# Left factors by VectorE shuffles, earlier layer-1 loads and chunks contracted in pairs in a three-layer feature-interaction kernel

## The edit

- Nine units (all four of layer 2 of A, three of B, two of C) get their replicas by VectorE's stream shuffle, one shuffle of 128x256 a tile, out of x_rep; the layout of x_rep is changed so that each group of 32 partitions holds the rows that its 64 partitions need. The selection matmuls, the split of x into three bf16 parts and ScalarE's copies out of PSUM are gone.
- Layer-1 left factors of B are loaded too; x_rep of B, C and D is loaded in four pieces. ScalarE's queue issues the stores and x_rep loads of B and C. The other loads stand in a new order, with seven replica units; small weights are packed into fewer loads.
- All but six accumulations are over 256 columns at once, in one half of the partitions, and alternate tile by tile with those of another chunk. PSUM banks, buffers (10 and 5 product slots for 4 and 3) and the order of products and contractions are new; GpSimd has 10 products for 12.
- No dummy matmuls stand ahead of the first selection; two stand behind layer 1 of A.

Cut to its core; in the orders of the loads, of ScalarE, VectorE and TensorE the removed lines are left out, as they stand in the kernel above. keep_right, subtract_high, split_low, split_high, split_middle, copy_fill and fill are removed.

```diff
+DVE_SLOTS, POOL_SLOTS = 10, 5
+
+
+SHUFFLED = [unit(2, A_, 1), unit(2, A_, 3), unit(2, A_, 2), unit(2, A_, 0), unit(2, B_, 0), unit(2, B_, 1), unit(2, B_, 2), unit(2, C_, 0), unit(2, C_, 3)]
+
+
+BY_HALVES = [(1, A_), (1, B_), (1, C_), (1, D_), (2, A_), (3, D_)]
+
+
+FIRST_BANK = {A_: 0, B_: 1, C_: 2, D_: 3}
+ACC_BANK = {(2, A_): 4, (3, D_): FIRST_BANK[D_], (3, A_): 5, (2, B_): 5, (2, C_): 6, (3, B_): 6, (3, C_): 7, (2, D_): 7}
+RIGHT_BANK = {(2, A_): 4, (0, C_): FIRST_BANK[C_], (0, D_): FIRST_BANK[D_]}
+
+TAKES_OVER = {(2, B_): (1, A_), (2, C_): (1, B_), (2, D_): (1, C_), (3, D_): (1, D_)}
+for c in range(CHUNKS):
+    ACC_BANK[1, c] = RIGHT_BANK[1, c] = FIRST_BANK[c]
+for x in ((2, B_), (2, C_), (2, D_)):
+    RIGHT_BANK[x] = RIGHT_BANK[TAKES_OVER[x]]
+FROM_SBUF = [(0, A_), (0, B_)]
+KEPT = [(1, A_), (1, C_), (2, B_), (2, C_)]
+SUMS12 = [(1, A_), (1, C_), (1, B_), (2, A_), (1, D_), (2, D_), (2, B_), (2, C_)]
+FILL_BANKS = (2, 3, 5, 6)
+TURN_BANK = 7
+TOWER1_BANKS = (4, 5, 0, 6)
+TOWER2_BANK, TOWER3_BANK = 7, 1
+WARM_UPS = (0, 2, 3)
...
-            if at_layer2 in FILLED:
-                eng.wait_ge(s_copy, copied(at_layer2))
+            if unit_of(x) in SHUFFLED:
+                eng.wait_ge(s_shuffled[x[1]], shuffled(x))
             else:
-                eng.wait_ge(s_loaded[at_layer2], 16 * 2)
+                eng.wait_ge(s_loaded[unit_of(x)], 16 * 2)
 
         def wait_x_rep(eng, c):
-            eng.wait_ge(s_xrep[c], 1 if c in (A_, B_) else 16)
+            eng.wait_ge(s_xrep[c], 1 if c == A_ else 16 * GROUPS)
...
+        def store(eng, c):
+
+            eng.wait_ge(s_gathered[c], 16 * CHUNK_GATHERS)
+            for k in range(2):
+                by_group = x_dram[c, k * M:(k + 1) * M, :].rearrange("m (g n) -> g m n", g=GROUPS)
+                eng.dma_start(by_group, x4[c][:]).then_inc(s_stored[c], 16)
+
+        def load_rep(eng, c):
+
+            eng.wait_ge(s_stored[c], 16 * 2)
+            for q in range(GROUPS):
+                first = q // 2 * T2
+                eng.dma_start(x_rep[c][q * M:(q + 1) * M, :], x_dram[c, first:first + M, :]).then_inc(s_xrep[c], 16)
+
...
-                    first = x_dram[c, 1 + q:1 + q + M, :]
+                    first = x_dram[c, q // 2 * T2 + 1 + q:q // 2 * T2 + 1 + q + M, :]
                     shifts = bass.AP(first.tensor, first.offset, [[CH, M], [GROUPS * CH, SHIFT_TILES], [1, CH]])
                     sp.dma_start(left1[c][q * M:(q + 1) * M, :, :], shifts).then_inc(s_left1[c], 16)
...
...
+            sp.dma_start(early_sb[:], early).then_inc(s_early, 16)
+            sp.dma_start(w2_sb[:], w2).then_inc(s_w[2], 16)
             sp.wait_ge(s_gathered[A_], 16 * CHUNK_GATHERS)
             sp.dma_start(w1_sb[:], w1).then_inc(s_w[1], 16)
+            load_left1(B_)
             load_left1(C_)
+            store(sp, D_)
+            load(C_, 1)
+            load_left1(D_)
             load(B_, 3)
+            load_rep(sp, D_)
+            load(D_, 3)
+            load(C_, 2)
+            load(D_, 2)
+            load(D_, 1)
+            load(D_, 0)
+            sp.dma_start(tower_sb[:], tower).then_inc(s_wt, 16)
+            sp.dma_start(wt1b_sb[:], wt1b).then_inc(s_wt, 16)
             sp.dma_start(sums3_ctx[H:, :], ctx_t).then_inc(s_wt, 16)
...
+            def evacuate(layer, c):
+
+                wait_accumulated(act, layer, c)
+                if (layer, c) in TAKES_OVER:
+                    wait_unread(act, *TAKES_OVER[layer, c])
+                if (layer, c) in KEPT:
+                    to, ready = xk[layer, c][:], s_xk[layer, c]
                 else:
-                    act.wait_ge(s_fill, FILLED.index(x) + 1)
-                nc.scalar.activation(x_bc[x[1]][:, tiles(x), :], two_banks(FILL_BANK[x]), ACT.Copy).then_inc(s_copy, 1)
-
-            def evacuate_half(layer, c, h, to, ready):
-                for q in range(2):
-                    nc.scalar.activation(to[q * H:(q + 1) * H, half(h)], acc(layer, c, h), ACT.Relu).then_inc(ready, 1)
-
-            def evacuate(layer, c, free=None):
-
-                wait_accumulated(act, layer, c)
-                if free:
-                    act.wait_ge(*free)
-                for h in range(2):
-                    if (layer, c) in IN_SBUF:
-                        evacuate_half(layer, c, h, xk[layer, c][:], s_xk[layer, c])
-                    else:
-                        evacuate_half(layer, c, h, right_psum(layer, c), s_right[layer, c])
+                    to, ready = right_psum(layer, c), s_right[layer, c]
+                for h in range(2 if (layer, c) in BY_HALVES else 1):
+                    columns = half(h) if (layer, c) in BY_HALVES else slice(0, CH)
+                    for q in range(2):
+                        nc.scalar.activation(to[q * H:(q + 1) * H, columns], acc(layer, c, h), ACT.Relu
+                                             ).then_inc(ready, 1)
+
+            def copy_kept(layer, c):
+
+                wait_kept(act, layer, c)
+                nc.scalar.activation(right_psum(layer, c), xk[layer, c][:], ACT.Copy).then_inc(s_right[layer, c], 1)
...
...
+            store(act, B_)
+            load_rep(act, B_)
+            store(act, C_)
+            load_rep(act, C_)
+            x_to_psum(C_)
             square(B_)
+            evacuate(1, A_)
+            copy_kept(1, A_)
+            square(C_)
             evacuate(1, B_)
+            evacuate(1, C_)
+            copy_kept(1, C_)
+            evacuate(2, A_)
             square(D_)
+            evacuate(1, D_)
+            evacuate(2, B_)
+            copy_kept(2, B_)
+            evacuate(2, C_)
+            copy_kept(2, C_)
+            evacuate(2, D_)
             evacuate3(B_)
             evacuate3(C_)
+            evacuate3(A_)
             evacuate3(D_)
...
+            def shuffle(x):
+                c = x[1]
+                assert SHUFFLED[len(spread_now)] == x
+                spread_now.append(x)
+                wait_x_rep(dve, c)
+                for t in range(x[2], x[2] + x[3]):
+                    nc.vector.stream_shuffle(x_bc[c][:, t, :], x_rep[c][:], [t] * M).then_inc(s_shuffled[c], 1)
...
+            shuffle(unit(2, A_, 1))
+            shuffle(unit(2, A_, 3))
+            shuffle(unit(2, A_, 2))
+            shuffle(unit(2, A_, 0))
+            shuffle(unit(2, B_, 0))
+            shuffle(unit(2, B_, 1))
+            shuffle(unit(2, B_, 2))
+            shuffle(unit(2, C_, 0))
+            multiply(unit(1, C_, 0))
+            multiply(unit(2, A_, 1))
+            multiply(unit(2, B_, 0))
+            multiply(unit(2, A_, 3))
             sum_dims(1, A_)
...
+            multiply(unit(2, C_, 1))
+            sum_dims(1, C_)
+            multiply(unit(2, B_, 2))
+            shuffle(unit(2, C_, 3))
+            multiply(unit(2, B_, 1))
+            multiply(unit(3, A_, 2))
+            multiply(unit(3, A_, 1))
+            multiply(unit(2, B_, 3))
             sum_dims(1, B_)
+            multiply(unit(2, D_, 3))
+            multiply(unit(2, D_, 2))
+            multiply(unit(3, A_, 3))
+            sum_dims(2, A_)
+            multiply(unit(2, D_, 1))
+            multiply(unit(3, B_, 3))
             multiply(unit(3, A_, 0))
+            multiply(unit(3, C_, 2))
+            multiply((2, D_, 0, 2))
+            multiply((2, D_, 2, 2))
+            sum_dims(1, D_)
+            multiply((3, C_, 4, 2))
+            multiply((3, C_, 6, 2))
+            multiply(unit(3, C_, 0))
             multiply(unit(3, B_, 0))
+            multiply(unit(3, D_, 0))
+            multiply(unit(3, D_, 2))
+            sum_dims(2, D_)
             sum_dims(2, B_)
             sum_dims(2, C_)
+            multiply(unit(3, D_, 3))
+            multiply(unit(3, D_, 1))
             sum_all3(A_)
+            sum_all3(C_)
             sum_all3(B_)
+            assert made == DVE_PRODUCTS and summed_now == SUMS12 and spread_now == SHUFFLED
...
             def contract(layer, c, w, z_tile, first, last):
+                if (layer, c) not in BY_HALVES:
+                    return nc.tensor.matmul(acc(layer, c, 0), w, z_tile, start=first, stop=last)
                 for h in range(2):
                     mm = nc.tensor.matmul(acc(layer, c, h), w, z_tile[:, half(h)], start=first, stop=last)
                 return mm
...
+            def accumulate_pair(lower, upper):
+
+                lower = [(x, j) for x in lower for j in range(x[3])]
+                upper = [(x, j) for x in upper for j in range(x[3])]
+                for k in range(UNIT):
+                    contract_tile(*lower[k])
+                    contract_tile(*upper[k])
...
             keep_warm(WARM_UPS[0], banks[:, TURN_BANK, :])
...
+            pe.wait_ge(s_early, 16)
+            turn()
+            fill1()
             pe.wait_ge(s_folded, 2)
             start_layer1(A_)
+            accumulate(*FIRST_TILES)
+            keep_warm(WARM_UPS[1], banks[:, TURN_BANK, :])
             start_layer1(B_)
+            accumulate(unit(1, B_, 0))
```

(195 more changed lines are left out.)

307 lines of the change are left out of this document (66 added, 241 removed).

## The program it belongs to

```python
# e: (512, 32 features, 16), gathered from 32 tables; weights are shared
xk = x0
for W in (W0, W1, W2):                       # W: 32 x hk x 64
    xk = relu(einsum('bmd,bhd,mhk->bkd', x0, xk, W))
    outs.append(sum(xk, axis=2))
z = concatenate(outs, axis=1).reshape(512, -1)
h = relu(concatenate([z, dense_ctx], axis=1) @ W_top1 + b_top1)
h = relu(h @ W_top2 + b_top2)
y = h @ W_top3
```

## The kernel as it stood

| | |
|---|---|
| time, median of 3 runs | 88.44 us (88.03 to 88.58) |
| profiled execution: its own time | 87.91 us |
| its span, slowest core (all cores) | 86.1 us (80.6 to 86.1) |
| PE, PEld busy | 63.7 us (74%), 49.5 us (57%) |
| DVE busy | 40.1 us (47%) |
| ACT, POOL busy | 21.2 us (25%), 44.0 us (51%) |
| DMA packets | 6186, 10.65 MB |

### One profiled run, no edit

How to read it: one execution, slowest core, us unless ns; L and a number is a source line. 1 busy time by engine, 2 the same in 40 slices (tenths; PEclk the granted TensorE clock), 3 DMA queues, 4 the chain that set the end, 5 groups by cost and what they waited for, 6 DMA issues and landing times.

```text
span 86.1 us, 1959 instructions; the slowest of 8 cores (80.6 to 86.1 us)
## 1 busy us (share of the span) xinstructions
PE 63.7 (74%) x706; PEld 49.5 (57%) x706; DVE 40.1 (47%) x61; ACT 21.2 (25%) x59; POOL 44.0 (51%) x33
## 2 busy tenths in 40 slices
PE   1999997279900499989939912099978994999881
PEld 0334473147600276859929901099968993998460
DVE  2002033240002978866995560595963937801340
ACT  3300042000002690894710006106320024010120
POOL 0187787787730000299999100073488599980000
PEclk9999999855597556999999999555899999999996
DMA  0883063114898048579999999999940000000000
GB/s 3 187 211 88 8 158 97 8 22 120 184 231 225 20 128 166 113 261 268 249 245 212 207 210 237 236 241 224 213 133 20 4 0 0 8 0 0 0 8 0
DMA packets 6186, 10.65 MB, mean 124 GB/s; under 512 B 2031, under 2 KB 3952, under 8 KB 6176
## 3 DMA queue, kind: packets, MB, share of 16 engines
q1 hardware_dynamic: 5664, 10.38, 51.4%
q0 software_dynamic: 512, 0.13, 2.0%
HBM read 10.35 MB, written 0.16 MB: 122 GB/s over the span
## 4 chain that ended last, share of the span: by engine, by line
issue 27%; PE 26%; SPq 21%; DMA 17%; DVE 4%; ACT 1%; DVEq 0%; ACTq 0%
PE banks L640 22%; DMA left<-x_dram 14%; SPq L291 9%; SPq L284 5%; DMA x_dram<-x 3%; DVE z L498 3%; SPq L271 3%; PE banks L675 2%; SPq L275 1%; PE banks L755 1%; PE banks L670 1%; ACT banks L387 1%; SPq L297 1%; SPq L298 0%; SPq L296 0%
## 5 line engine op out<-in xcount | busy, mean ns | idle before, releaser
L348 POOL TENSOR_TENSOR zp<-x_bc,xk 128x1024 f32<-128x1024 f32 x12 | 28.1, 2366 | 24.6 <-ACT xk L387 11.7
L640 PE MATMUL banks<-z,w_sb 128*64 128x128 f32 x384 | 28.0, 296 | 9.1 <-DVE z L498 6.4
L640 PEld LDWEIGHTS banks<-z,w_sb 128*64 128x64 f32 x384 | 23.8, 149 | 11.9 <-issue 11.8
L498 DVE TENSOR_TENSOR z<-x_bc,banks 128x1024 f32<-128x1024 f32 x15 | 17.7, 1216 | 5.1 <-PE banks L640 4.1
L338 POOL DMA_INDIRECT x<-table_dram,rows x16 | 15.5, 971 | 5.5 <-issue 4.6
L640 PE MATMUL banks<-zp,w_sb 128*64 128x128 f32 x192 | 13.3, 282 | 0.0
L640 PEld LDWEIGHTS banks<-zp,w_sb 128*64 128x64 f32 x192 | 11.8, 144 | 0.2 <-issue 0.2
L613 PE MATMUL banks<-idle 128*128 128x512 bf16 x36 | 10.2, 451 | 1.9 <-DVE idle L529 1.9
L387 ACT ACTIVATE banks<-banks 64x128 f32<-64x128 f32 x24 | 6.0, 249 | 12.8 <-PE banks L640 12.3
L640 PE MATMUL banks<-squares,w_sb 32*64 32x128 f32 x16 | 2.0, 325 | 8.7 <-ACT squares L367 8.7
L613 PEld LDWEIGHTS banks<-idle 128*128 128x128 bf16 x36 | 3.9, 113 | 7.4 <-issue 4.8
(11 more groups left out here) (43 smaller groups left out, 32.4 us busy)
## 6 DMA issues: line engine op xcount, KB each, us to landing
x_bc<-x_dram SPq DMA_DIRECT2D x22, 256.0 KB, 9.0
w_sb<-w_dram SPq DMA_DIRECT2D x2, 512.0 KB, 6.7
left<-x_dram SPq DMA_DIRECT2D x8, 128.0 KB, 6.1
wt_sb<-wt_dram SPq DMA_DIRECT2D x1, 512.0 KB
sel_sb<-sel_dram SPq DMA_DIRECT2D x1, 384.0 KB
group_turn_sb<-group_turn_dram SPq DMA_DIRECT2D x1, 322.0 KB, 3.1
x<-table_dram,rows POOLq DMA_INDIRECT x16
x_rep<-x_dram SPq DMA_DIRECT2D x2, 128.0 KB
```

The source lines that it names most:

```text
L348: nc.gpsimd.tensor_tensor(z_slot(x), x_bc[c][:, tiles(x), :], xk[layer - 1, c][:].unsqueeze(1).broadcast_to([P, UNIT, CH]), ALU.mult).then ...
L498: nc.vector.tensor_tensor(z_slot(x), left, right.unsqueeze(1).broadcast_to([P, x[3], CH]), ALU.mult).then_inc(s_z, 1)
L640: mm = nc.tensor.matmul(acc(layer, c, h), w, z_tile[:, half(h)], start=first, stop=last)
```

## Forecast, written ahead of the run

Loads and VectorE, rather than TensorE alone, were taken to bound the kernel. Contractions ending at 70 to 72 us plus a 5.8 us tail gave a span of 77 to 78, eight under 86.1; off 88.44, 80.0 us, range 76.0 to 85.5.

## On the chip

Faster: a run takes 6.6% less time than it did.

The changed kernel takes 82.18 us (median of 10 runs, 81.69 to 83.66), against 87.9 us (87.28 to 88.58) for the kernel before in the runs beside it: ratio 0.934, 95% interval 0.929 to 0.939. The forecast was 80.0 us, 76.0 to 85.5.

The account below looks back on a forecast made before the run.

Parts of the forecast that it names:

- fewer loads and an earlier place: Load queue: seven units loaded instead of eleven, and the last chunk's left factors near the front of the queue.
- by about 38 us, and that stall gone: Chunk D's layer-1 left factors: there by about 38 us instead of 54.6, ending the chain's 11.93 us wait for them.
- Shuffles: VectorE: 36 shuffles of 256 columns at 0.33 us, some 12 us, 11 of them ahead of the first unit product.
- Start of the steady stretch: VectorE: shuffles run from near 17.5 us to near 30 us, where unit products begin; first product before at 28.6 us.
- End of the products and of the contractions: VectorE's work ends at 68 us against 74.3 before; TensorE's contractions at 70 to 72 us against 80.3.
- the 5.8 us it was: Tail from the last contraction to the end of the span: unchanged at 5.8 us.
- The sum: End of contractions plus tail: span 77 to 78 us, eight under 86.1; eight off 88.44 us gives 80.
- Pairing chunks: TensorE: pairing keeps both halves of the array in use and halves the instructions, counted as nothing to 1 us.
- The rival of the forecast: Shuffles take 0.7 us each, first selections run at half clock; steady stretch 14 us late, 91 us; slower given 0.07.

Follow-up runs that it names:

- a variant as fast as the changed kernel: Changed kernel with the two units of each pair contracted one after the other instead of tile by tile; 82.6 us.

## Afterwards

### Why the prediction was right, with the tail mis-sized

The forecast was 80.0 us in a range of 76.0 to 85.5, faster; measured were 82.18 us, 5.8 us under the kernel before.

**The main cause is that four replica units of 512 KB less are loaded, so that the other loads are issued sooner and wait less, and chunk D can start its layer 1 11.4 us earlier (43.4 for 54.8 us).** Of the nine units whose replicas VectorE now makes by shuffles, four (two of B, two of C) were loaded before; this takes the loaded units from eleven to seven. With these four loaded again, and nothing else undone, the kernel took 91.5 us: D's layer 1 started at 50.4 us, the first unit product 3.0 us later, and the whole gain was lost although VectorE had 16 shuffles less. Most of D's delay there is one of issue: its x_rep (the copy of its rows that layer 1 multiplies) went out 5.1 us later, in part because SyncE waits for a small store of C's rows that landed in 7.25 instead of 2.48 us. The prediction had this mechanism, fewer loads and an earlier place, and not the waits of the issuing engine. Of the 11.4 us between the landing of D's last load in the two kernels, 7.3 are that it is issued earlier (35.33 for 42.66 us) and 4.1 that it is under way for 7.84 instead of 11.93 us.

**D's place in the order is part of it, about 3.5 us of the 5.8.** The changed kernel with D's loads behind three replica units of B and C took 85.8 us, 3.5 more than a variant as fast as the changed kernel on the same chip: D's layer 1 started at 46.2 us. In the kernel before, D's loads moved ahead of C's replicas cost 1.7 us. That does not show that order is worth nothing there: SyncE stood still for 5.3 us until D's store had landed, C's first replica was issued 9 us later (44.1 for 35.1 us), and VectorE's products kept their old order. The prediction named volume and place together and did not part them. The two do not add up to the gain: taking back the volume alone cost 9.5 us, more than the whole.

**D's factors "by about 38 us, and that stall gone": half right.** The left factors were issued by 32.5 us and no load of left factors took over 5.7 us, so they were there by about 38. The forecast did not look at D's x_rep, which the new order puts behind them: GpSimd waited 2.97 us for it, to 43.2 us, and TensorE stood idle 2.09 us, where it had been 2.76. The stall shrank and did not go.

**Shuffles: right.** I took 0.33 us each from neighbouring operations, 12 us for 36; they start 0.34 us apart, each 0.44 us long. By the Trainium skill's page "VectorE: DVE Perf Modes", section "The perf-mode tier table", a shuffle of 2048 elements takes about 2400 ns; scaled to 256 that is an estimate of 0.3 us, and the trace is a little above it.

**Start of the steady stretch: 30 us forecast, 31.8 measured.** The shuffles were priced as one run; between them VectorE waits 2.52 us for B's x_rep and 1.59 us for C's, less what the earlier start at 16.4 us gives back.

**End of the products and of the contractions: right.** 68 us forecast and 69.6 measured for VectorE's last product; 70 to 72 us forecast and 71.7 measured for the last contraction.

**The step that failed is the tail, "the 5.8 us it was".** It measured 8.6 us. The change makes the array of the dummy matmuls f32 instead of bf16, a line that I read past and that the diff shown here leaves out:

```diff
-        idle = sb("idle", [P, BANK], BF16)
+        idle = sb("idle", [P, BANK])
```

The three dummies before the last tower stage took 2.77 us, where the same three took 0.82 us before. They also stand on the path now; before, they ran while TensorE had to wait for the last sums. Without them the kernel took 79.3 us, 2.7 less, with the contractions ending at the same place and a tail of 6.1 us. This term is larger than the distance of the point from the measured time (2.2 us).

**Some of the closeness is luck.** The sum gives a span of 77 to 78 us, and it was 80.3. To reach a time, eight was taken off the median of 88.44, though the span of 86.1 belongs to an execution of 87.91 us; with its offset of 1.8 us the middle of the sum, 77.5, gives 79.3 and not 80.0.

**Pairing chunks: worth nothing, as forecast.** In pairs, TensorE starts two records of 256 columns every 0.215 us, 54 ns per 128 columns; before, units of 16 records of 128 columns started 0.88 us apart, 55 ns a record. Contracting a pair's units one after the other left the time within 0.3 us.

**The rival of the forecast, each shuffle 0.7 us and selections at half clock, a steady stretch 14 us late, came true in one part only.** The shuffles did not double. The selections ran at half the rate: eight dummies ahead of them brought them from 3.62 to 1.89 us, but that changed the time by 0.6 us at most, because the stretch behind them waits for x_rep. The rival's 91 us did not follow from its terms either: 14 us on top of 80 are 94.

What stays open: making A's replicas by shuffles instead of by selection matmuls was not undone by itself, nor was moving D's layer-1 product from VectorE to GpSimd, nor was issuing the stores and x_rep loads of B and C from ScalarE's queue. What TensorE's half clock costs was not tried: the granted clock was 0.50 from 25 to 32 us, in a pause of 11.9 us, and the next two units of 16 records took 1.98 us each, where such a unit took 1.09 at full clock.

### What to carry to other kernels

Where transfers share one set of queues, making a replica on an engine with slack can be worth more than the engine time it costs: with 5.5 us of shuffles the kernel was 9.5 us faster than with the same replicas loaded. Before changing the order of loads, look for what the issuing engine waits for: a load placed right behind the store that it needs held up every load behind it by 5.3 us. Check the data type of every dummy matmul and whether it stands on the path: here three of them cost more than the miss of the forecast.

### What was unexpected on the hardware

- Small transfers suffer with the traffic around them, whichever engine issues them: the last 32 KB piece of a store issued from ScalarE's queue landed in 2.48 us in the changed kernel and in 7.25 us with one 512 KB replica unit more issued by SyncE at the same time (2.5 to 4.0 and 5.8 to 7.3 us over the cores whose chain goes through it). The Trainium skill's page "Trainium Kernel Development and Optimization", section "Key Constraints", says that transfers issued from SP, ACT and POOL all run on the same 16 DMA engines and interleave; this case's trace agrees, by these two numbers.
- TensorE overlapped matmuls of different column halves that stood four apart in the program, with no loss against tile-by-tile order (0.3 us between the two kernels). The Trainium skill's page "TensorE: Matmul & The Clock Gate", section "Part 3: Packing small matmuls — row/col tiling", says that matmuls at different tile positions run concurrently; the trace agrees (a record every 0.21 us in each half). The same section says that matmuls start strictly in program order; here the trace shows the starts of two units alternating, and the measurement decides.
- Three f32 dummies of 512 columns took 2.77 us, three bf16 ones 0.82 us.
